# Attention with the probabilities as stationary weights: o comes out with tokens on the partitions

### What is the reference?

```python
q = (Q @ WQ.T).reshape(N, ql, HEADS, DK)
k = (K @ WK.T).reshape(N, kl, HEADS, DK)
v = (V @ WV.T).reshape(N, kl, HEADS, DV)
compat = jnp.einsum('nqhk,nlhk->nhql', q, k) / jnp.sqrt(jnp.float32(DK))
compat = jnp.where(causal, compat, -jnp.inf)
weights = jax.nn.softmax(compat, axis=3)
attn = jnp.einsum('nhqk,nkhv->nqhv', weights, v).reshape(N, ql, HEADS * DV)
return attn @ WO.T + bO
...
x = x + _L0_xattn_ref(_layernorm(x, axis=-1), ctx_1024, ctx_1024, ...)
x = x + _L0_ffn_ref(_layernorm(x, axis=-1), ...)
x = x + _L1_xattn_ref(_layernorm(x, axis=-1), ctx_1024, ctx_1024, ...)
x = x + _L1_ffn_ref(_layernorm(x, axis=-1), ...)
```

### What does the change do?

In the product with V the operands trade places. For each head the 128x128 block of probabilities is loaded as the stationary operand, and nine columns of `vaug` (eight of V and the ones) are the moving one. The result stands in bank PV with tokens on the partitions, in the same columns that the transposes had written in TQ. VectorE reads it there. ScalarE's copy to `pve`, the four transposes and two semaphores are gone. TensorE's wait before the next product is now for VectorE's `on`, and the wait for `q1` moves to the turn of qpad at the step's end.

```diff
@@ ScalarE
-                if isin(t):
-                    act.wait_ge(pv_r, QUADS * (t + 1))
-                    if not early(t):
-                        act.wait_ge(otr_r, t - 1)
-                    act.activation(k.pve[:, par, :], PV[:], ACT.Copy).then_inc(pvc_r, 1)
@@ VectorE
-                    dve.wait_ge(otr_r, t + 1)
-                    pv = TQ[:].rearrange("p (h d) -> p h d", d=SLOTS)
+                    dve.wait_ge(pv_r, QUADS * (t + 1))
+                    pv = PV[:].rearrange("p (h d) -> p h d", d=SLOTS)
@@ TensorE
                 if isin(t):
                     pe.wait_ge(vaug_r, t + 1)
                     if not early(t, 1):
-                        pe.wait_ge(pvc_r, t)
+                        pe.wait_ge(on_r, t)
                     for q in range(QUADS):
                         pe.wait_ge(prob_r, QUADS * t + q + 1)
                         for j in range(PER):
-
-                            mm = pe.matmul(PV[SLOTS * j:SLOTS * (j + 1), q * S:q * S + S],
-                                           k.vaug[par][:, PER * q + j, :], k.pt[q][:, j, :], start=True, stop=True)
+                            h = PER * q + j
+                            mm = pe.matmul(PV[:, SLOTS * h:SLOTS * h + HD + 1], k.pt[q][:, j, :],
+                                           k.vaug[par][:, h, 0:HD + 1], start=True, stop=True)
                         mm.then_inc(pv_r, 1)
@@
-                if isin(t):
-
-                    pe.wait_ge(pvc_r, t + 1)
-                    if isin(b):
-                        pe.wait_ge(q1_r, b + 1)
-                    for q in range(QUADS):
-                        mm = pe.transpose(TQ[:, q * S:q * S + S], k.pve[:, par, q * S:q * S + S], k.ident[:])
-                    mm.then_inc(otr_r, 1)
@@
                 if isin(p):
                     pe.wait_ge(qpad_r, 2 * (p + 1))
-                    if isin(t):
-                        pe.wait_ge(on_r, t + 1)
+                    if isin(b):
+                        pe.wait_ge(q1_r, b + 1)
                     turn(pe, TQ, k.qpad[pp], k.identr, qtr_r)
```

More of the change, by code:

```diff
@@ L205, in attention_room @@
     k.kvraw = sb("kvraw", [128, 2, 2 * D])
-    k.pve = sb("pve", [128, 2, QUADS * S])
     k.rt = sb("rope_tmp", [128, 2, 2, D])
@@ L268, in attention @@
     (xn_r, kv_r, kvc_r, xt_r, xtc_r, q_r, qc_r, kpad_r, ktr_r, kd_r, qpad_r, qtr_r, q1_r, vaug_r,
-     s_r, max_r, slot_r, rez_r, q2tr_r, q2_r, st_r, exp_r, prob_r, pv_r, pvc_r, otr_r, on_r, ot_r, otc_r, op_r,
+     s_r, max_r, slot_r, rez_r, q2tr_r, q2_r, st_r, exp_r, prob_r, pv_r, on_r, ot_r, otc_r, op_r,
      res_r, var_r, rstd_r, kspin_r, khi_r, qspin_r, qhi_r, den_r, slot0_r, stat_r, bias_r, bo_r, qbias_r) = map(sem, (
@@ L272, in attention @@
         "qpad", "q_turned", "q1", "vaug", "scores", "max", "slots", "rezeroed", "q2_turned", "q2",
-        "scoresT", "exp", "probs", "pv", "pv_copied", "pv_turned", "o", "oT", "oT_copied", "outproj",
+        "scoresT", "exp", "probs", "pv", "o", "oT", "oT_copied", "outproj",
         "residual", "var", "rstd", "k_spun", "k_high", "q_spun", "q_high", "den", "slot0", "stat",
```

### Where does the old version spend its time?

How to read it: one execution, slowest core, us unless ns; L and a number is a source line. 1 busy time by engine, 2 the same in 40 slices (tenths; PEclk the granted TensorE clock), 3 DMA queues, 4 the chain that set the end, 5 groups by cost and what they waited for, 6 DMA issues and landing times. The chain is left out here.

```text
span 777.6 us, 12923 instructions
## 1 busy us (share of the span) xinstructions
PE 607.9 (78%) x3539; PEld 456.5 (59%) x3554; DVE 434.5 (56%) x1018; ACT 367.1 (47%) x766; POOL 411.6 (53%) x636
## 2 busy tenths in 40 slices
PE   1689899863599999768888888441599999999854
PEld 0466666631467877446666665241387878878642
DVE  2557676529534444366767675437363566566455
ACT  1256666533477777425656566511233344344421
POOL 2346666427257877654545452293364556566332
PEclk9889999965689999857979899655799999999977
DMA  3363234500000000012222222000643322320000
GB/s 85 78 201 95 73 78 133 172 15 1 0 1 0 2 0 0 7 34 59 72 57 71 64 66 55 11 0 2 195 136 95 109 73 66 120 78 31 1 14 14
DMA packets 55941, 45.93 MB, mean 59 GB/s; under 512 B 7296, under 2 KB 46224, under 8 KB 54992
## 3 DMA queue, kind: packets, MB, share of 16 engines
q1 hardware_dynamic: 55888, 45.30, 20.5%
HBM read 27.32 MB, written 1.18 MB: 37 GB/s over the span
## 5 line engine op out<-in xcount | busy, mean ns | idle before, releaser
L1087 POOL TENSOR_TENSOR z_low<-hw,z_high 128x512 fp32r<-128x512 f32 x64 | 82.2, 1295 | 86.1 <-ACT z_high L1169 81.1
L923 POOL TENSOR_TENSOR z_low<-hw,z_high 128x512 fp32r<-128x512 f32 x64 | 82.7, 1293 | 34.7 <-ACT z_high L961 32.8
L447 DVE TENSOR_REDUCE negm<-bank 128x4 f32<-128x512 f32 x128 | 82.4, 683 | 16.4 <-PE bank L519 15.4
L1169 ACT ACTIVATE z_high<-hw 128x512 fp32r<-128x512 f32 x64 | 40.1, 635 | 101.3 <-DVE hw L1121 98.7
L896 PE MATMUL bank<-z_high,proj_high 128*128 128x512 f32 x192 | 77.6, 404 | 12.4 <-POOL z_low L1087 9.6
L392 ACT ACTIVATE pt<-bank 128x512 f32<-128x512 f32 x128 | 69.8, 595 | 33.7 <-PE bank L526 33.4
L950 DVE TENSOR_TENSOR hw<-hs,bank 128x512 f32<-128x512 f32 x64 | 44.0, 688 | 64.6 <-POOL z_low L923 47.7
L897 PE MATMUL bank<-z_high,proj_low 128*128 128x512 f32 x192 | 76.9, 400 | 0.0
L1121 DVE TENSOR_TENSOR hw<-tT,wb 128x512 f32<-128x512 f32 x64 | 57.2, 919 | 33.5 <-POOL z_low L1087 19.3
L898 PE MATMUL bank<-z_low,proj_high 128*128 128x512 f32 x192 | 75.5, 393 | 0.0
L526 PE MATMUL bank<-q2exp,kd 128*128 128x512 f32 x128 | 56.0, 490 | 18.2 <-ACT pt L392 10.5
(11 more groups left out here) (205 smaller groups left out, 1424.4 us busy)
## 6 DMA issues: line engine op xcount, KB each, us to landing
wb<-wrows SPq DMA_DIRECT2D x64, 256.0 KB, 3.4
kexp<-kd SPq DMA_DIRECT2D x128, 64.0 KB, 2.1
q2exp<-q SPq DMA_DIRECT2D x128, 64.0 KB, 2.1
proj<-in_proj SPq DMA_DIRECT2D x3, 1024.0 KB, 5.3
ctxc<-in_ctxT SPq DMA_DIRECT2D x32, 64.0 KB, 2.0
ew<-in_ew SPq DMA_DIRECT2D x2, 1024.0 KB
x_res<-in_x SPq DMA_DIRECT2D x1, 1024.0 KB, 4.9
proj_o<-in_proj SPq DMA_DIRECT2D x1, 1024.0 KB, 5.8
```

Of the source, the lines that this page charges most:

```text
L447: dve.tensor_reduce(k.negm[:, par, PER * q:PER * q + PER], SC[q % 2][:].rearrange("p (h s) -> p h s", s=S), AX.X, ALU.max, negate=True).th ...
L923: eng.tensor_tensor(k.zl[v % Z][:], k.hw[v % 2][:], r2(k.zh[v % Z][:]), ALU.subtract).then_inc(low_r, 1)
L1087: pool.tensor_tensor(k.zl[v % Z][:], k.hw[v % 2][:], r2(k.zh[v % Z][:]), ALU.subtract).then_inc(low_r, 1)
```

### How fast was the old version?

| what | value |
|---|---|
| median of 3 runs | 786.21 us (775.51 to 788.0) |
| the profiled execution | 779.61 us, span 777.6 us |
| PE busy | 607.9 us, 78% of the span |
| PEld busy (weight loads) | 456.5 us, 59% |
| DVE / ACT / POOL busy | 434.5 / 367.1 / 411.6 us |
| PE busy from 50 to 150 us (attention 0) | 90.42 us of 100 |
| PE busy from 400 to 450 us (attention 1) | 43.81 us of 50 |

### What happened to the run time?

New time over old: 1.1165, so slower.

The changed kernel takes 870.0 us (median of four runs, 866.4 to 871.9) against 780.9 us before in the same comparison. The four runs before took 774.9 to 788.0 us; a fourth, faster one brought their median down from the 786.2 us given above. The ratio is 1.1165, with a 95% interval of 1.104 to 1.1289: 89 us slower. The profiled execution took 871.61 us, with a span of 869.6 us.

What follows compares the result with a forecast made beforehand. TensorE was taken to bound the attention. Per step, 3.5 us of loads less 1.08 (old product) and 0.45 (transposes) gave +2.0; less 0.3, plus 0.1: +1.8, over 32 steps 58 us, 844 from 786, range 808 to 885.

Steps and rivals of the forecast that it cites:

- The pace of the loads: In the product with V, each 128-column weight load takes 0.11 us, so a step's 32 loads take 3.5 us.
- the slope of the prediction: For TensorE's weight loads, 0.8 ns more per column, from 116 ns at 32 columns and 194 ns at 128.
- The short matmuls: The 32 nine-column matmuls of a step: if they don't overlap the loads, each adds some 0.03 us.
- The strongest way to the other side: Wide loads follow each other at about 0.03 us, block near 1.0 us, kernel about 770 us; faster by over 2%: 0.07.
- Nearly one for one: In the 32 attention steps, what TensorE gains or loses moves the attention's end by nearly the same time.
- the term: Removing four transposes from each attention step saves TensorE 0.60 us, counted as about 0.45 when packed against their neighbours.
- The idle time that the block fills: TensorE's idle time ahead of the scores, filled by the longer block: 0.3 us taken off each step.
- the step that failed on size: TensorE's clock, taken from the old rows (1.00 in attention 0, 0.86 in attention 1): 0.1 us added for loads in attention 1.

### Why was the prediction right in its direction and short in its size?

The forecast was 844 us, slower, with a range of 808 to 885; the kernel took 870.0 us, 89 us more than before, where 58 had been forecast. The kernel is slower for two reasons: its block of 128-column loads is 2.56 us longer in each step at the full clock, and, the larger part, TensorE's clock falls in it and stays at half speed for work that had run at the full clock. The number that shows the second: with the same loads and 128 moving columns instead of nine, the kernel took 808.0 us instead of 870.0, its block stayed at 3.66 us, and the granted clock rose from 0.80 to 1.00 in attention 0.

- **The pace of the loads was right.** The prediction read from the old rows how much longer a weight load is for each column, and gave 0.11 us for each 128-column load, 3.5 us for the 32 of a step; the block took 3.64 us at the full clock. With loads of 64 columns it took 2.03 us, so the difference is 1.61 us for 32 times 64 columns, 0.8 ns a column, the slope of the prediction. The Trainium skill, "TensorE: Matmul & The Clock Gate", section "LDWEIGHTS (loading the stationary operand)", gives columns / 1.2 in ns, an estimate of 107 ns for 128 columns; the traces agree with it as the distance between two loads, (3.64 - 0.26) / 31 = 0.109 us, where 0.26 us is the record of one nine-column matmul.
- **The short matmuls are free.** The prediction kept 0.03 us each for its upper end, in case they did not overlap the loads. With nine, 32 and 128 moving columns the block took 3.64, 3.66 and 3.66 us: the loads hide them all.
- **The strongest way to the other side did not come.** Wide loads at the 0.03 us of the old 32-column ones would have given 770 us. The old form ran 32 matmuls with 128 moving columns, four column groups of the array side by side, in 1.08 us, against 3.66 us when each has a 128-column load of its own. That the groups overlapped is an estimate from rows: in the kernel before, the expert block's matmuls of 512 columns follow one another every 0.23 us at a clock of 1.00 (at 255 to 261 us), so 32 streams of 128 columns in series would take some 1.9 us. How much of the difference is the groups and how much the shorter loads was not tried by itself. The Trainium skill, "TensorEngine Tiling (Array Packing)", section "When to Use Tiling", names 4x column tiling for a stationary side of 32 columns. The swap gave that up.
- **"Nearly one for one" did not hold for TensorE's work.** The prediction took a busy share of 90% to mean that whatever TensorE gains or loses in a step moves the end, and counted 0.45 us for the four transposes. With the copy and the transposes removed and the old product kept, the kernel took 782.1 us against 781.4: no gain, where the term stood for 14. TensorE waited for the transfer of the spread-out `q2` instead. Behind the longer block the term was right all the same. With 128 moving columns, at a clock of 1.00, the first scores behind the block start 2.48 us later than before and the transposed scores only 2.04, so 0.44 us came back there: the longer block had used up the slack.
- **The idle time that the block fills was put too low.** With 128 moving columns the mean step of attention 0 grew by 1.5 us, where a step without a wait for transfers grew by 2.0 (9.52 against 7.56). In its fifteen steps TensorE had waited 8.5 us in all for transfers before, and 1.7 with the longer block: some 0.45 us a step, an estimate, where the prediction took off 0.3.
- **The clock was the step that failed on size.** The prediction carried the clock of the old rows over to the new kernel, with 0.1 us for attention 1. In fact the granted clock fell from 1.00 to 0.80 in attention 0 and from 0.86 to 0.69 in attention 1. Attention 0, fifteen steps long, went from 125.0 to 175.5 us; with the clock kept up by 128 moving columns it took 147.7. So of 50.5 us, 22.7 are the longer block less what the transposes and the waits gave back, and 27.8 the clock. Attention 1 took 137.7, 175.9 and 147.5 us in the same three kernels. In the whole kernel it is 27 us above before with the clock kept up, and 62 us more with nine columns. The first figure has a gain in it, for the wide stream also lifts attention 1 to 1.00 from the 0.86 to 0.94 that it had before. The clock was seen to fall inside the block, from 1.00 to 0.50, while PE and PEld were both shown as 100% busy. The Trainium skill, "TensorE: Matmul & The Clock Gate", section "Part 1: The HAM clock gate (the "warmup" mystery)", says that a gate passes a part of the array's pulses by how busy the array has lately been, with 1.2 and 2.4 GHz as its levels; the two levels are those of these rows (0.50 and 1.00). The busy share that the rows print is not that measure of how busy the array is: it was 100% when the clock fell.

What stays open: why attention 1 has a lower clock than attention 0 in every form but the widest, and how much of its loss is waits of its own (its turn of `kpad` waited 1.28 us for VectorE in some steps before).

### What carries over to other kernels?

Before the operands of a matmul trade places, count the columns to be loaded as well as those to be streamed: a result of eight features per head is cheaper as a 32-column stationary operand in four column groups (1.08 us for 32 instructions) than as nine columns behind a 128-column load each (3.64 us). Then ask what the new stretch does to TensorE's clock: a block with little streaming is paid for again by what runs behind it, here more than the block itself cost. And a busy share near 90% does not say how much a step shrinks when work is taken away: the same transposes were worth nothing in the old step and 0.44 us behind the longer block. Look for the transfer that the next stage needs, as it may be about to become the wait.

### What did the runs show of the hardware that was not expected?

- The records of PE and PEld say 100% busy while the granted clock falls. In these kernels the moving columns decided the clock at equal loads: 0.80 with nine, 0.86 with 32, 1.00 with 128 (100 to 150 us), for 870, 852 and 808 us. With loads of 64 columns and nine moving ones it was 0.97 in the same stretch, and 0.70 from 400 to 450 us, where nine columns behind 128-column loads had 0.69.
- A kernel that streams more for nothing was faster than the one with nine columns, though slower than the kernel before: results computed to be overwritten cost no time of their own (3.66 against 3.64 us) and saved 62 us.
- The pattern is regular: the block took 4.36, 3.64 and 4.25 us in three successive steps, as the clock fell within it or just behind it.
